# A second shared-expert chunk computed ahead of the routed experts

## The chip, the cores and the metric

One core of a Trainium2 chip runs the whole program in one launch. The metric is device time in microseconds: the kernel before takes 676.31 us, the median of three runs (676.27 to 676.91). Below, PE is TensorE, DVE is VectorE, ACT is ScalarE, POOL is GpSimd and SP is SyncE, the queue that issues most loads.

## The reference, cut to what matters

Two layers run over 2048 tokens of width 256: attention over heads, a mixture of experts, a state-space block (called the scan here), and a gated MLP, each behind a layer norm and with a residual. The change lies in the mixture of experts alone:

```python
x = hidden_states.reshape(-1, h)                 # 2048 x 256, normed
scores = softmax(x @ gate_weight.T)              # 8 experts
topk_w, topk_idx = top_k(scores, 2)              # two per token, weights normed to 1
g = silu(x @ w_gate[e].T) * (x @ w_up[e].T)      # expert width 176
y = sum over the two experts of weight * (g @ w_down[e].T)
y = y + (silu(x @ sw_gate.T) * (x @ sw_up.T)) @ sw_down.T   # shared expert, width 352
```

Every token goes through the shared expert, and through two of eight routed ones. The sum of both, added to x, is what the next layer norm reads.

## The kernel before

Every float product is computed as three matmuls (`mm3`, lines 388 to 390): each operand is split into a high part, which ACT copies, and a low part, which DVE subtracts. So a value on its way from one product to the next passes ACT (Silu, then the high copy) and DVE (the multiplication, then the low part).

The 2048 tokens are four chunks of 512 (`NC` = 4), each of four tiles of 128 rows (`TPC`). The shared expert's hidden width of 352 is three pieces of 128, 128 and 96, so there are twelve steps n = 3 * chunk + piece. One step is an **up pair** on PE (`up(n)`: gate and up product, 12 matmuls of 512 columns), `silu(n)` and `high(n)` on ACT, `mult(n)` and `low(n)` on DVE. When the three pieces of a chunk are there, PE runs `down(c)`: four tiles of nine matmuls, each of which DVE adds to the residual X (`add_shared(c)`, four additions). The output of a down tile alternates between two banks, so its third tile waits until the first has been added.

Each engine runs its own program in written order and waits on semaphores. What stands in a row there, around the change:

- PE: the shared steps 0 and 1, the counting of tokens per expert (L1864, L1866), step 2, then two lane passes (L1874, 16 small matmuls each) that turn slots into row numbers, `down(0)`, and after a wait for four additions (`s_sadd`, `SHARED_FIRST * TPC`) the 39 routed expert tiles.
- DVE: a chain of small steps from the token counts to slots (L1642 to L1660), the comparisons `in_tile`, `in_lane` and `in_row` (L1664, L1670, L1676) that the lane passes multiply, the row numbers `row_i` (L1693), and between them the DVE half of the shared steps and `placed_low(i)`, which makes the low part of the routed experts' weights.
- ACT: the Silu and high copies, and `rows_by_lane` (L1345), which makes half of `in_row`.
- POOL: 39 gathers of token rows (`gx`, L1233), which wait for `row_i`; after the experts 32 gathers of expert rows (`xs`, L1241), two per token tile.

`SHARED_FIRST` = 1 chunk of the shared expert stands ahead of the routed experts. The other three follow them: PE runs the up pairs 3 to 11, with `down(c)` after the second up pair of the next chunk; DVE's `shared` has in its row the low parts of the scan's input weights (`split_low`, at n = 5 and 6), the eight steps that add chunk 0's expert rows to X (`combine`, L749, at n = 8), and the layer norm of chunk 0 (`norm_moments` at n = 9, `norm_scale` at n = 11), with which the scan begins. `combine` runs over the four tiles of the chunk for the first expert, then for the second, and waits at each tile for both of its gathers.

Of the kernel before, what the change touches and what calls it, by code (L numbers as in the profile page):

```python
# [45 lines left out]
def build_program(nc, x, consts, wq, bq, wkv, bkv, gate_t, w_gu_t, w_down_t, sw_gu_t, sw_down_t, w_in, conv_w,  # L46
# [4 lines left out]
    with ExitStack() as ctx:  # L51
# [266 lines left out]
        LOADS_B = LOADS_A  # L318
# [10 lines left out]
        def placed_low(dve, i):  # L329
            high, low, _ = placed[i]  # L330
            dve.wait_ge(s_phi, i + 1)
            nc.vector.tensor_tensor(low, low.bitcast(F32), high.bitcast(F32), ALU.subtract).then_inc(s_elo, 1)
# [22 lines left out]
        def wait_staged(eng, n):  # L355
            eng.wait_ge(s_wld[n % 2], 16 * (dmas_before[n] + len(loads[n])))

        def need(eng, semaphore, value):

            if not isinstance(value, int) or value > 0:  # L360
                eng.wait_ge(semaphore, value)

        def split_high(act, n):
            wait_staged(act, n)
            for high, _, _, part in loads[n]:
                if n == W_OUT:
                    act.wait_ge(s_cload, 16 * 6)
                    for m in range(DI // P):
                        last = nc.scalar.activation(part[:, m, :], part[:, m, :], ACT.Copy, scale=nw[:, m:m + 1])
                    last.then_inc(s_wscaled, 1)  # L370
                    act.wait_ge(s_wscaled, 1)
                    act.wait_ge(s_sdn, NT)
                last = nc.scalar.activation(high, part, ACT.Copy)
            last.then_inc(s_whi, 1)

        def split_low(eng, builder, n):
            wait_staged(eng, n)
            eng.wait_ge(s_whi, n + 1)
            for high, low, _, part in loads[n]:
                last = builder.tensor_tensor(low, part, high.bitcast(F32), ALU.subtract)  # L380
            last.then_inc(s_wolo if n == W_OUT else s_wlo, 1)
# [8 lines left out]
            return nc.tensor.matmul(o, al, bh, start=False, stop=last)  # L390


        SHARED_FIRST = 1
        UNROLL = 8
        LOOPED = 4 + (SLOT_TILES - 5) // UNROLL * UNROLL
        INV_HD = float(HD) ** -0.5
# [869 lines left out]
        def norm_sqrt(act, n):  # L1266
            part = slice(n % NC * TPC, (n % NC + 1) * TPC)
            act.wait_ge(s_var, n + 1)
            nc.scalar.activation(std[:, part], var[:, part], ACT.Sqrt).then_inc(s_std, 1)

        def norm_high(act, n):
            for k in range(KT):
                act.wait_ge(s_xT, KT * n + k + 1)
                nc.scalar.activation(xTh[:, n % NC, k, :], norm_bank(n, k)[:], ACT.Copy).then_inc(s_xTh, 1)

        @block.scalar
        def _(act):
# [65 lines left out]
            def rows_by_lane():  # L1343
                act.wait_ge(s_inv, 1)
                a(in_row[:, :, :, 0, :], in_tile[:], ACT.Copy, scale=own_lane[:]).then_inc(s_inrow, 1)  # L1345

            def silu(n):
                m = FS_TILES[n % 3][1]
                act.wait_ge(s_up, n + 1)
                need(act, s_shl, n - 2)  # L1350
                a(s_act[n % 3][0:m, :], banks[n % 2][0:m, :], ACT.Silu).then_inc(s_sact, 1)

            def high(n):
                m = FS_TILES[n % 3][1]
                act.wait_ge(s_sh, n + 1)
                need(act, s_sdn, n // 3 * TPC)
                a(shh[0:m, n % 3, :], s_act[n % 3][0:m, :], ACT.Copy).then_inc(s_shh, 1)

            def shared(first, end):
                silu(3 * first)  # L1360
                for n in range(3 * first + 1, 3 * end):
                    silu(n)
                    high(n - 1)
                    if n == 1:
                        rows_by_lane()
                    if n in (5, 6):
                        split_high(act, LOADS_B + n - 5)
                    if n == 10:
                        norm_sqrt(act, 2 * NC)
                if end == NC:  # L1370
                    norm_high(act, 2 * NC)
                high(3 * end - 1)

            shared(0, SHARED_FIRST)

# [21 lines left out]
            def store_rows(j, u):  # L1397
                act.wait_ge(s_yo, j + 1)
                act.dma_start(ys_dram[bass.ds(j * P, P), :], yo[u % 2][:]).then_inc(s_yst[u % 2], 16)
# [29 lines left out]
            store_rows(j, j)  # L1429
            shared(SHARED_FIRST, NC)  # L1430
            if upto < 3:
# [45 lines left out]
        def norm_scale(dve, n):  # L1477

            norm_rstd(dve, n)
            for i in range(TPC):  # L1480
                norm_rows(dve, n, i)
# [10 lines left out]
        def _(dve):  # L1492
            v = nc.vector
# [79 lines left out]
            def link(ins):  # L1573
                step[0] += 1
                ins.then_inc(s_route, 1)
                dve.wait_ge(s_route, step[0])
# [40 lines left out]
            def mult(n):  # L1617
                m = FS_TILES[n % 3][1]
                dve.wait_ge(s_sact, n + 1)
                v.tensor_tensor(s_act[n % 3][0:m, :], s_act[n % 3][0:m, :], banks[2 + n % 2][0:m, :], ALU.mult).then_inc(s_sh, 1)  # L1620

            def low(n):
                m = FS_TILES[n % 3][1]
                dve.wait_ge(s_shh, n + 1)
                v.tensor_tensor(shl[0:m, n % 3, :], s_act[n % 3][0:m, :], shh[0:m, n % 3, :].bitcast(F32),
                                ALU.subtract).then_inc(s_shl, 1)

            def add_row_tile(t):
                dve.wait_ge(s_sdn, t + 1)
                v.tensor_tensor(X[:, t, :], X[:, t, :], banks[5 + t % 2][:, 0:DM], ALU.add).then_inc(s_sadd, 1)  # L1630

            def add_shared(c):
                for t in range(c * TPC, (c + 1) * TPC):
                    add_row_tile(t)
# [23 lines left out]
            link(v.tensor_scalar(lane_i[:], slot_i[:], P - 1, None, ALU.bitwise_and))  # L1658
            link(v.tensor_copy(lane_f, lane_i[:]))
            link(v.tensor_tensor(base_f, split_slot[:, 0], lane_f, ALU.subtract))  # L1660
            dve.wait_ge(s_xst, 16 * NC)
            by_tile = [P, NT, SLOT_TILES]
            for k in range(TOPK):
# [12 lines left out]
                last = v.tensor_tensor(in_row[:, k, :, 1, :], in_tile[:, k],  # L1676
                                       bc(chunk_no[:].rearrange("p (t o) -> p t o", o=1), by_tile), ALU.mult)
            last.then_inc(s_inrow, 1)
            mult(2)
            low(1)  # L1680
            mark_lanes(1)
            low(2)
            je = [1, SLOT_TILES, E]
# [9 lines left out]
            v.tensor_copy(row_i[:], row_f[:, 1, :]).then_inc(s_row, 1)  # L1693
            placed_low(dve, 3)
            add_shared(0)
            placed_low(dve, 4)

            def shared(first, end):
                mult(3 * first)
                for n in range(3 * first + 1, 3 * end):  # L1700
                    if n == 11:
                        norm_scale(dve, 2 * NC)
                    mult(n)
                    if n % 3 == 1 and n // 3 > first:
                        add_shared(n // 3 - 1)
                    low(n - 1)
                    if n in (5, 6):
                        split_low(dve, v, LOADS_B + n - 5)
                    if n == 8:
                        for k in range(TOPK):  # L1710
                            for t in range(TPC):
                                combine(dve, t, k)
                    if n == 9:
                        dve.wait_ge(s_comb, TPC)
                        norm_moments(dve, 2 * NC)
                dve_rest(dve, 2 * NC)
                low(3 * end - 1)
                add_shared(NC - 1)
# [39 lines left out]
            hidden_low(j, j)  # L1758
            shared(SHARED_FIRST, NC)
            if upto < 3:  # L1760
# [20 lines left out]
        def _(pe):  # L1781
# [60 lines left out]
            def down(c):  # L1842
                pe.wait_ge(s_shl, 3 * (c + 1))
                for i in range(TPC):
                    t = c * TPC + i
                    need(pe, s_sadd, t - 1)
                    for k, (_, m) in enumerate(FS_TILES):
                        cols = slice(i * P, (i + 1) * P)
                        last = mm3(banks[5 + t % 2][:, 0:DM], shh[0:m, k, cols], shl[0:m, k, cols], sdh[0:m, k, :], sdl[0:m, k, :],
                                   k == 0, k == 2)  # L1850
                    last.then_inc(s_sdn, 1)

            def shared(n, first):
                up(n)
                if n % 3 == 1 and n // 3 > first:
                    down(n // 3 - 1)
# [9 lines left out]
                last = mm(rank[:, (t + 1) * E:], ones_b[:], bc(picked[:, t:t + 1, :], [P, NT - t, E]), start=False, stop=t == NT - 1)  # L1866
            last.then_inc(s_rank, 1)
            shared(2, 0)

            pe.wait_ge(s_inrow, 2)  # L1870
            for k in range(TOPK):
# [3 lines left out]
                              in_row[:, k, t].rearrange("p two j -> p (two j)"), start=k + t == 0, stop=k * NT + t == TOPK * NT - 1)  # L1875
            last.then_inc(s_rowp, 1)
            down(0)

            pe.wait_ge(s_elo, 4)
            pe.wait_ge(s_slots, 1)  # L1880
            pe.wait_ge(s_sadd, SHARED_FIRST * TPC)

# [69 lines left out]
            pe.wait_ge(s_yo, SLOT_TILES)  # L1952
            for n in range(3 * SHARED_FIRST, 3 * NC):
                shared(n, SHARED_FIRST)
            pe_norm(pe, 2 * NC)
# [49 lines left out]
```

## Time and profile before

| | |
|---|---|
| median of three runs | 676.31 us |
| the profiled execution's own time | 678.21 us |
| its span | 676.3 us |
| busy: PE, DVE, ACT, POOL | 83%, 67%, 45%, 30% of the span |
| mean granted clock of PE | 0.929 of full |

A busy share is a mean over stages with different limits. The expert stage begins at 112.67 us of the span and the shared expert's later chunks at 223.33 us; what the change is worth lies in the stretches just before the one and just after the other.

### The profile page before, as it was taken

The numbers are of one execution on the slowest core, as the hardware profiler recorded it, in microseconds if no ns is written. First come the engines' busy times: TensorE is split into PE (matmuls) and PEld (weight loads), VectorE is DVE, ScalarE is ACT, GpSimd is POOL, SyncE is SP. The second block draws the span as 40 slices with busy tenths as digits, with TensorE's granted clock in tenths as the row PEclk, the third lists the DMA queues.
The fourth block names the chain that finished last, engine by engine and source line by source line (L and its number), as shares of the span: only waits on it lengthen the run. The fifth ranks groups of instructions, "written<-read, shape, count | busy, mean of one in ns | idle before, by whom it ended". The sixth has DMA issues, their size and how long they took to land. (4 is left out here: it accounts for less than half of the span.)

```text
span 676.3 us, 9742 instructions
## 1 busy us (share of the span) xinstructions
PE 564.3 (83%) x3111; PEld 455.9 (67%) x3112; DVE 456.4 (67%) x942; ACT 302.3 (45%) x644; POOL 205.7 (30%) x164
## 2 busy tenths in 40 slices
PE   1922937999999998779897599999997988899997
PEld 1921526888878776657675456677776766889897
DVE  5989898444334374978864599999996757455331
ACT  2561631444445424667677533344445534234220
POOL 1076005333331332514000398888740000000000
PEclk9975887999889998899998799999997989899999
DMA  8300601233222421201000000000050000000001
GB/s 306 103 0 31 182 0 52 90 94 109 78 88 75 142 70 48 62 10 55 0 1 0 0 1 1 1 0 0 0 186 1 0 1 0 1 31 1 32 1 63
DMA packets 23156, 32.42 MB, mean 48 GB/s; under 512 B 3857, under 2 KB 18673, under 8 KB 23121
## 3 DMA queue, kind: packets, MB, share of 16 engines
q1 hardware_dynamic: 14096, 17.55, 7.9%
q0 software_dynamic: 3408, 9.31, 4.9%
q10 hardware_dynamic: 5616, 5.11, 2.2%
q8 instruction: 20, 0.33, 0.2%
q14 instruction: 16, 0.12, 0.1%
HBM read 22.66 MB, written 9.31 MB: 47 GB/s over the span
## 5 line engine op out<-in xcount | busy, mean ns | idle before, releaser
L1233 POOL DMA_INDIRECT gx<-normed_rows,row_i x39 | 38.6, 989 | 101.9 <-PE bank L1890 59.5
L1776 PE MATMUL bank<-K,xhat 128*128 128x128 f32 x128 | 24.8, 333 | 41.2 <-DVE xhat L1466 41.1
L1241 POOL DMA_INDIRECT xs<-slots_out,slot_i x32 | 37.1, 1159 | 69.2 <-DVE X L749 39.2
L388 PE MATMUL bank<-xTh,w1h 128*128 128x512 f32 x128 | 52.8, 412 | 4.0 <-DVE xTl L1488 4.0
L1061 DVE TENSOR_TENSOR stage<-stage,bank 128x512 f32<-128x512 f32 x32 | 22.0, 687 | 44.3 <-ACT stage L1018 44.3
L720 POOL TENSOR_TENSOR R<-K,dts 128x1024 f32<-128x1024 f32 x16 | 32.1, 2009 | 64.6 <-DVE dts L831 64.6
L389 PE MATMUL bank<-xTl,w1h 128*128 128x512 f32 x128 | 50.5, 394 | 0.0
L390 PE MATMUL bank<-xTh,w1l 128*128 128x512 f32 x128 | 50.4, 394 | 0.0
L1776 PEld LDWEIGHTS bank<-K,xhat 128*128 128x128 f32 x128 | 18.2, 165 | 47.4 <-issue 40.0
L1018 ACT ACTIVATE stage<-bank 128x512 f32<-128x512 f32 x32 | 19.1, 598 | 68.0 <-PE bank L390 68.0
L772 DVE SCALAR_TENSOR_TENSOR cv<-xin,cw,cv 128x512 f32<-128x512 f32 x48 | 35.8, 745 | 12.3 <-ACT cv L578 12.2
L388 PE MATMUL bank<-w2h,hh 128*128 128x256 f32 x128 | 37.3, 291 | 2.6 <-DVE w2l L1057 2.6
L1723 DVE TENSOR_TENSOR gxl<-bank,gxh 128x256 fp32r<-128x256 f32 x39 | 16.5, 424 | 31.8 <-ACT gxh L1379 31.8
L389 PE MATMUL bank<-w2l,hh 128*128 128x256 f32 x128 | 36.9, 289 | 0.0
L524 PEld LDWEIGHTS bank<-xdt,Mt 128*128 128x128 f32 x256 | 30.7, 192 | 9.3 <-issue 7.7
L390 PE MATMUL bank<-w2h,hl 128*128 128x256 f32 x128 | 36.9, 288 | 0.0
L388 PE MATMUL bank<-guh,gxh 128*128 x78 | 29.5, 379 | 6.8 <-DVE gxl L1723 6.8
L1729 DVE TENSOR_TENSOR eg<-e_act,bank 128x176 f32<-128x176 f32 x39 | 13.2, 337 | 27.5 <-ACT e_act L1384 24.6
L388 PEld LDWEIGHTS bank<-xTh,w1h 128*128 128x128 f32 x128 | 24.4, 191 | 10.7 <-DVE xTl L1488 4.6
L524 PE MATMUL bank<-xdt,Mt 128*128 128x64 f32 x256 | 30.6, 273 | 1.3 <-DVE ya L935 1.3
L907 DVE TENSOR_TENSOR Mt<-Em,CBm 128x1024 f32<-128x1024 f32 x16 | 27.2, 1702 | 4.8 <-ACT Em L692 3.0
L516 PE MATMUL bank<-R,K 128*128 128x512 f32 x64 | 30.1, 593 | 0.0
(292 smaller groups left out, 1842.4 us busy)
## 6 DMA issues: line engine op xcount, KB each, us to landing
slots_out<-yo ACTq DMA_DIRECT2D x39, 128.0 KB, 1.7
gul<-in_w_gu_t SPq DMA_DIRECT2D x4, 704.0 KB, 9.0
X<-in_x SPq DMA_DIRECT2D x4, 512.0 KB, 6.5
normed_rows<-xhat SPq DMA_DIRECT2D x4, 512.0 KB, 3.6
w_raw<-in_w_t SPq DMA_DIRECT2D x4, 512.0 KB, 5.5
out<-X SPq DMA_DIRECT2D x4, 512.0 KB, 2.9
stage<-in_w_in SPq DMA_DIRECT2D x2, 644.0 KB, 4.9
d1l<-in_w_down_t SPq DMA_DIRECT2D x2, 512.0 KB, 5.7
```

Of the source, the lines that this page charges most:

```text
L388: nc.tensor.matmul(o, ah, bh, start=first, stop=False)
L389: nc.tensor.matmul(o, ah, bl, start=False, stop=False)
L390: return nc.tensor.matmul(o, al, bh, start=False, stop=last)
L516: last = nc.tensor.matmul(banks[1 + i][:], after, R[b][:, half_, :].rearrange("p h l -> p (h l)"), start=True, stop=True)
L524: last = nc.tensor.matmul(banks[3][:, h * HP:(h + 1) * HP], Mt[b][:, h, :], xdt[b][:, h, :], start=True, stop=True)
L720: g.tensor_tensor(R[b][:], bc(tri.rearrange("p (o l) -> p o l", o=1), full), bc(dts[:, 2, one, :].rearrange("p o h -> p h o"), full), ALU. ...
L772: v.scalar_tensor_tensor(cv[n % 3][:], xin[n % 3][:, k:k + CH], cw[:, m, k:k + 1], cv[n % 3][:], ALU.mult, ALU.add).then_inc(s_conv, 1)
L907: nc.vector.tensor_tensor(Mt[b][:], Em[:], bc(CBm[b][:].rearrange("p (o l) -> p o l", o=1), [P, NH, P]), ALU.mult).then_inc(s_Mt, 1)
L1061: v.tensor_tensor(h_act[n % 3][:], h_act[n % 3][:], banks[2 + n % 2][:], ALU.mult).then_inc(s_hm, 1)
L1233: g.indirect_dma_start(gx[j % 4][:], None, xn_dram, bass.IndirectOffsetOnAxis(row_i[:, j:j + 1], 0)).then_inc(s_gx[j % 4], 16)
L1241: g.indirect_dma_start(got[t % 4][:, k, :], None, ys_dram, bass.IndirectOffsetOnAxis(slot_i[:, k, t:t + 1], 0)).then_inc(s_got[t % 4], 16)
L1776: last = nc.tensor.transpose(norm_bank(n, k)[:, i * P:(i + 1) * P], xhat[:, c * TPC + i, k * P:(k + 1) * P], ident)
```

## The change

`SHARED_FIRST` becomes 2: chunk 1 of the shared expert (steps 3 to 5, `down(1)`, `add_shared(1)`) stands ahead of the routed experts, and only chunks 2 and 3 follow them. On PE the up pairs 3 and 4 stand before the lane passes, the up pair 5 and `down(1)` after `down(0)`; the routed experts wait for eight additions instead of four. On ACT `silu(2)` and `high(1)` stand ahead of `rows_by_lane`. On DVE `mult(2)` and `low(1)` move ahead of `in_tile`, and the work of chunk 1 stands between `add_shared(0)` and the first expert step. After the experts the weight split, the combination and the norm moments each stand at another n.

```diff
-        SHARED_FIRST = 1
+        SHARED_FIRST = 2
...
             def shared(first, end):
                 silu(3 * first)
                 for n in range(3 * first + 1, 3 * end):
-                    silu(n)
-                    high(n - 1)
-                    if n == 1:
+                    if n == 3:
+                        high(n - 1)
+                        silu(n)
+                    else:
+                        silu(n)
+                        high(n - 1)
+                    if n == 2:
                         rows_by_lane()
-                    if n in (5, 6):
-                        split_high(act, LOADS_B + n - 5)
+                    if n in (7, 8):
+                        split_high(act, LOADS_B + n - 7)
...
             link(v.tensor_tensor(base_f, split_slot[:, 0], lane_f, ALU.subtract))
+            mult(2)
+            low(1)
             dve.wait_ge(s_xst, 16 * NC)
...
             last.then_inc(s_inrow, 1)
-            mult(2)
-            low(1)
             mark_lanes(1)
             low(2)
...
             placed_low(dve, 3)
             add_shared(0)
+            mult(3)
+            mult(4)
+            low(3)
+            mult(5)
+            low(4)
             placed_low(dve, 4)
+            low(5)
+            add_shared(1)
...
                     low(n - 1)
-                    if n in (5, 6):
-                        split_low(dve, v, LOADS_B + n - 5)
-                    if n == 8:
+                    if n in (7, 8):
+                        split_low(dve, v, LOADS_B + n - 7)
+                    if n == 9:
                         for k in range(TOPK):
                             for t in range(TPC):
                                 combine(dve, t, k)
-                    if n == 9:
+                    if n == 10:
                         dve.wait_ge(s_comb, TPC)
                         norm_moments(dve, 2 * NC)
...
             last.then_inc(s_rank, 1)
             shared(2, 0)
+            shared(3, 1)
+            shared(4, 1)
 
             pe.wait_ge(s_inrow, 2)
...
             last.then_inc(s_rowp, 1)
             down(0)
+            shared(5, 1)
+            down(1)
 
             pe.wait_ge(s_elo, 4)
```

DVE ahead of the lane passes, before the change; `s_act` with `bank` is a `mult`, `shl` a `low`, and the last two rows here are the second lane comparison and `low(2)`:

```order
L1660 TENSOR_TENSOR split_slot<-split_slot 128x32
L1664 TENSOR_TENSOR in_tile<-split_slot,tile_base 128x624 x2
L1670 TENSOR_TENSOR in_lane<-split_slot,lane_no 128x2048
L1676 TENSOR_TENSOR in_row<-in_tile,chunk_no 128x16x39 x2
L1620 TENSOR_TENSOR s_act<-s_act,bank 96x512
L1625 TENSOR_TENSOR shl<-s_act,shh 128x512
L1670 TENSOR_TENSOR in_lane<-split_slot,lane_no 128x2048
L1625 TENSOR_TENSOR shl<-s_act,shh 96x512
```

The same place on DVE with the change:

```order
L1664 TENSOR_TENSOR split_slot<-split_slot 128x32
L1624 TENSOR_TENSOR s_act<-s_act,bank 96x512
L1629 TENSOR_TENSOR shl<-s_act,shh 128x512
L1670 TENSOR_TENSOR in_tile<-split_slot,tile_base 128x624 x2
L1676 TENSOR_TENSOR in_lane<-split_slot,lane_no 128x2048
L1682 TENSOR_TENSOR in_row<-in_tile,chunk_no 128x16x39 x2
L1676 TENSOR_TENSOR in_lane<-split_slot,lane_no 128x2048
L1629 TENSOR_TENSOR shl<-s_act,shh 96x512
```

`mult(2)` and `low(1)` moved from behind `in_row` to ahead of `in_tile`; the second `in_lane` has the same work ahead of it as before.

DVE from the row numbers to the first expert step (`gxl`), before the change; `gul` and `d1l` are two of the `placed_low`, `X` the additions:

```order
L1693 CAST row_i<-row_f 128x39
L332 TENSOR_TENSOR gul<-gul,guh 128x1408
L1630 TENSOR_TENSOR X<-X,bank 128x256 x4
L332 TENSOR_TENSOR d1l<-d1l,d1h 128x1024
L1723 TENSOR_TENSOR gxl<-bank,gxh 128x256
```

The same place on DVE with the change:

```order
L1697 CAST row_i<-row_f 128x39
L332 TENSOR_TENSOR gul<-gul,guh 128x1408
L1634 TENSOR_TENSOR X<-X,bank 128x256 x4
L1624 TENSOR_TENSOR s_act<-s_act,bank 128x512 x2
L1629 TENSOR_TENSOR shl<-s_act,shh 128x512
L1624 TENSOR_TENSOR s_act<-s_act,bank 96x512
L1629 TENSOR_TENSOR shl<-s_act,shh 128x512
L332 TENSOR_TENSOR d1l<-d1l,d1h 128x1024
L1629 TENSOR_TENSOR shl<-s_act,shh 96x512
L1634 TENSOR_TENSOR X<-X,bank 128x256 x4
L1734 TENSOR_TENSOR gxl<-bank,gxh 128x256
```

Three `mult`, three `low` and four more additions now stand ahead of the first `gxl`, and `d1l` stands between the last two `low`.

DVE after the experts, from the additions of chunk 1 to the norm's `rstd`, before the change; `X` from `xs,gates` is `combine`, `stats`, `mv` and `var` are the norm moments:

```order
L1630 TENSOR_TENSOR X<-X,bank 128x256 x4
L1625 TENSOR_TENSOR shl<-s_act,shh 128x512
L1620 TENSOR_TENSOR s_act<-s_act,bank 96x512
L1625 TENSOR_TENSOR shl<-s_act,shh 128x512
L749 SCALAR_TENSOR_TENSOR X<-xs,gates,X 128x256 x8
L1620 TENSOR_TENSOR s_act<-s_act,bank 128x512
L1625 TENSOR_TENSOR shl<-s_act,shh 96x512
L1443 BN_STATS stats<-X 128x6 x4
L1448 BN_AGGR mv<-stats 128x2 x4
L1453 TENSOR_SCALAR var<-mv 128x4
L1620 TENSOR_TENSOR s_act<-s_act,bank 128x512
L1630 TENSOR_TENSOR X<-X,bank 128x256 x4
```

The same place on DVE with the change, where the only additions ahead of `rstd` are those of chunk 2:

```order
L380 TENSOR_TENSOR wil<-stage,wih 128x1288
L1624 TENSOR_TENSOR s_act<-s_act,bank 128x512
L1629 TENSOR_TENSOR shl<-s_act,shh 96x512
L749 SCALAR_TENSOR_TENSOR X<-xs,gates,X 128x256 x8
L1624 TENSOR_TENSOR s_act<-s_act,bank 128x512
L1634 TENSOR_TENSOR X<-X,bank 128x256 x4
L1629 TENSOR_TENSOR shl<-s_act,shh 128x512
L1447 BN_STATS stats<-X 128x6 x4
L1452 BN_AGGR mv<-stats 128x2 x4
L1457 TENSOR_SCALAR var<-mv 128x4
L1462 RECIPROCAL rstd<-std 128x4
```

`combine` now stands right ahead of the `mult` and the additions of chunk 2, and the norm moments stand behind those additions and the `low` that follows them, instead of ahead of them.

## Rows read from the trace of the kernel before

**Rows 1.** Timeline of PE before the experts: start us, us, what, [idle before <-releaser].
```profile
90.69 0.48 PE L388 MATMUL bank<-xTh,sguh 128*96 128x512 f32 x1 [2.48 <-DVE s_act L1620]
...
101.12 1.22 PE L1874 MATMUL bank<-in_row,in_lane 128*128 128x78 bf16 x16 [7.39 <-DVE in_row L1676]
104.52 1.22 PE L1874 MATMUL bank<-in_row,in_lane 128*128 128x78 bf16 x16 [2.17 <-DVE in_lane L1670]
105.54 0.56 PE L388 MATMUL bank<-sdh,shh 128*128 128x256 f32 x1
...
112.67 0.63 PE L1890 MATMUL bank<-K,gx 128*128 128x128 f32 x4 [0.75 <-DVE X L1630]
```

**Rows 2.** Timeline of DVE before the experts.
```profile
95.90 1.53 DVE L1664 TENSOR_TENSOR in_tile<-split_slot,tile_base 128x624 bf16<-128x624 f32 x2
...
100.98 0.68 DVE L1620 TENSOR_TENSOR s_act<-s_act,bank 96x512 f32<-96x512 f32 x1
...
102.18 2.28 DVE L1670 TENSOR_TENSOR in_lane<-split_slot,lane_no 128x2048 bf16<-128x2048 f32 x1
...
106.29 0.18 DVE L1691 COPY row_f<-bank 128x39 f32<-128x39 f32 x1
...
108.36 0.41 DVE L1630 TENSOR_TENSOR X<-X,bank 128x256 f32<-128x256 f32 x1
...
111.96 0.42 DVE L1630 TENSOR_TENSOR X<-X,bank 128x256 f32<-128x256 f32 x1 [0.65 <-PE bank L390]
112.30 1.22 DVE L332 TENSOR_TENSOR d1l<-d1l,d1h 128x1024 fp32r<-128x1024 f32 x1
```

**Rows 3.** Windows by stretch: us, busy (x count) by engine, PEclk, DMA share, GB/s.
```profile
96.00:97.00 1.00, 0.00 (x0) 0.00 (x0) 1.00 (x2) 0.00 (x0) 0.00 (x0) 0.53 0.00 0
...
167.00:175.00 8.00, 7.71 (x30) 6.80 (x30) 1.94 (x5) 2.17 (x6) 1.13 (x2) 0.57 0.21 66
...
191.00:196.00 5.00, 4.47 (x19) 4.04 (x20) 0.98 (x3) 1.18 (x4) 0.44 (x1) 0.66 0.18 56
...
241.00:242.00 1.00, 1.00 (x9) 0.94 (x9) 0.35 (x2) 0.00 (x0) 0.00 (x0) 1.00 0.00 0
```

**Rows 4.** Timeline of PE after the experts: first matmuls of steps, and one in the scan.
```profile
223.33 0.50 PE L388 MATMUL bank<-xTh,sguh 128*128 128x512 f32 x1 [0.47 <-ACT yo L1395]
...
231.68 0.39 PE L388 MATMUL bank<-xTh,sguh 128*128 128x512 f32 x1
...
237.21 0.28 PE L388 MATMUL bank<-sdh,shh 128*128 128x256 f32 x1
...
241.77 0.40 PE L388 MATMUL bank<-xTh,sguh 128*96 128x512 f32 x1
...
256.04 0.40 PE L388 MATMUL bank<-xTh,sguh 128*96 128x512 f32 x1
...
284.74 0.80 PE L388 MATMUL bank<-wih,xTh 128*128 128x512 f32 x1 [3.63 <-DVE dts L849]
```

**Rows 5.** Timeline of ACT: the first shared Silu after the experts, and the norm's root.
```profile
226.38 0.60 ACT L1351 ACTIVATE s_act<-bank 128x512 f32<-128x512 f32 x1 [3.10 <-PE bank L390]
...
258.24 0.20 ACT L1269 ACTIVATE std<-var 128x4 f32<-128x4 f32 x1
```

**Rows 6.** Timeline of DVE after the experts.
```profile
241.97 0.42 DVE L1630 TENSOR_TENSOR X<-X,bank 128x256 f32<-128x256 f32 x1 [0.65 <-PE bank L390]
...
246.58 3.25 DVE L749 SCALAR_TENSOR_TENSOR X<-xs,gates,X 128x256 f32<-128x256 f32 x8
...
250.94 1.40 DVE L1443 BATCH_NORM_STATS2 stats<-X 128x6 f32<-128x256 f32 x4
...
252.66 0.17 DVE L1453 TENSOR_SCALAR var<-mv 128x4 f32<-128x4 f32 x1
...
256.96 0.69 DVE L1625 TENSOR_TENSOR shl<-s_act,shh 128x512 fp32r<-128x512 f32 x1 [0.30 <-ACT shh L1357]
```

**Rows 7.** Timeline of POOL: the eighth of the gathers of expert rows.
```profile
238.15 1.22 POOL L1241 DMA_INDIRECT xs<-slots_out,slot_i  x1 [0.30 <-issue]
```

## The prediction

> **What bounds the kernel now.** The page's busy shares say little, since each stage has its own limit, so I read the timelines of the two stages that the change touches, engine by engine, PE first: the bracket behind a row names what PE waited for. Ahead of the experts PE is not the bound. The first lane pass comes after 7.39 us of idle time, which DVE's `in_row` ends, the second after 2.17, ended by `in_lane`, and the experts begin when DVE's fourth addition is there [rows 1]. DVE works through its row without a stop as far as the row numbers: the copy that reads the second lane pass starts with nothing to wait for [rows 2]. So DVE's order sets this stage. Then the windows, for the clock: it went from its upper level (2.4 GHz, shown as 1.00) to the lower (1.2 GHz, 0.5) around 96, PE being idle in front of the first lane pass [rows 1, 3]. After the experts it is the other way round: from 223.33 to 241.77 the up pairs and the down tiles follow each other with no bracket but the first 0.47 [rows 4]. There PE is the bound, and work taken away is time saved, until something else is late. What that is decides the change.
>
> **Units.** Five up pairs run from 223.33 to 237.21 [rows 4]: 13.88 / 5 = 2.78 each. Four down tiles take 237.21 to 241.77, 4.56, or 1.14 each; with their last addition 5.18 (to 241.97 + 0.42) [rows 4, 6]. At the low clock `down(0)` with its last addition took 105.54 to 112.38, 6.84 [rows 1, 2]: 1.66 more. A Silu starts 3.05 after its up pair [rows 4, 5]. `mult` and `low` follow each other at 0.60 (the two from 100.98 to 102.18, 1.20) [rows 2]; a high copy is taken as such a step too, 0.63 from its share of the 1.6 below.
>
> **Part 1, in the gap (free).** Up pair 3 follows up pair 2: 90.69 + 2.78 = 93.5 to 96.3. Up pair 4 needs `mult(2)`, which now starts at 95.90, where `in_tile` started [rows 2], so it runs 96.5 to 99.3. Both lie in the 7.39 us gap: 5.56 us of PE time at no cost. The price is on DVE: `mult(2)` and `low(1)` ahead of `in_tile` push the first lane pass by 1.20, to 102.3. But the same two steps are gone from behind `in_row`, so the second `in_lane` still starts at 102.18, the second lane pass at 104.52, and the row numbers are ready as before. The gathers on POOL behind them move by nothing. If this cover goes, the price is at most those 1.20 us.
>
> The clock here is open from both sides. PE now idles 3.0 us (99.3 to 102.3) ahead of the lane pass. The row of the 2.48 us wait shows a 512-column matmul at 0.48, the one of the 3.63 us wait at 0.80, low clock [rows 1, 4]. The nearer row, 2.48 by 0.5 against 0.63, is the one that kept it; I take the full clock for `down(0)`. Then its third tile waits for the first addition, which cannot start before 108.36 on DVE's row: 108.36 + 0.41 + two tiles of 1.14 + 0.42 = 111.5, against 112.4 before. If the low clock stays, nothing of this 0.9 comes. The Trainium skill ("TensorE: Matmul & The Clock Gate", section "HAM oscillation — how this bites in real kernels") says that matmuls in bursts with waits between them fall back to half rate and pay for warming up again, and that joining them keeps the rate; by it the joined up pairs help here, and the sum would be the 0.9 better that I take, while the new waits below would cost what I charge.
>
> **Part 2, ahead of the experts (costs).** Behind `add_shared(0)` on DVE, at 111.5, comes `mult(3)`, to 112.1, and only then may the up pair 5 start, as it overwrites the banks that `mult(3)` reads. Up pair 5: 112.1 to 114.9. `silu(5)` at 112.1 + 3.05 = 115.15, 0.60 long; `mult(5)` to 116.35; `high(4)` stands behind `silu(5)` on ACT and is ready by then; `low(4)` to 117.0; `placed_low(4)` 1.22 [rows 2] to 118.2, with `high(5)` beneath it; `low(5)` to 118.9. `down(1)` waits for that: PE idles 114.9 to 118.9, 4.0 us, queued behind the wait are all routed experts, and no other matmul can fill it. Waits of 3.63 and 7.39 were followed by low-clock matmuls [rows 1, 4], so `down(1)` takes 6.84: to 125.75. The experts' first transpose came 0.29 after the last addition (112.67 against 112.38) [rows 1, 2]; so it comes at 126.05 instead of 112.67. **Cost 13.4 us** (11.7 with `down(1)` at the full clock; 14.3 if `down(0)` is slow too). The gathers of the first expert rows land meanwhile, but they were not what the first transpose waited for, so that is worth nothing. `placed_low(4)` stood just ahead of the first `gxl` and beside the copy that this step waits for, so its move gains nothing either.
>
> **Part 3, after the experts (gains).** PE loses three up pairs and a down, 3 x 2.78 + 4.56 = 12.9 us. The chain that the scan waits for is chunk 0's norm, and it hangs on `combine`. In before's times: up pairs 6 to 10 end at 237.2, and down tiles 8 and 9 follow. `combine` waits for the gathers of four tiles; the eighth is issued at 238.15 [rows 7], and no DMA moved anything from 241.0 [rows 3], so I take 241.0 for its landing. One step of `combine` is 3.25 / 8 = 0.41 [rows 6]. The order is all tiles for the first expert, then all for the second, so one step and four more follow: 243.05. Before, `combine` began at 246.58, long after the gathers; now they are what is late. Then `mult(10)` to 243.65 and the first addition to 244.1. PE's down tile 10 waits for that with idle time since about 239.5, 4.6 us, so again I charge the low clock: two tiles and the addition are 2.3 + 1.66, 248.1. From the down's end to the end of the next `low` it took 256.04 to 257.65, 1.6 [rows 4, 6]: 249.7. The norm moments, 250.94 to 252.83, 1.9 [rows 6], were hidden beneath PE and are now on this path: 251.6. The root follows, at 251.65 instead of 258.24 [rows 5]. **Gain 6.6 us** (8.25 at the full clock). The weight splits moved from n = 5 and 6 to 7 and 8 stay beneath the up pairs and the gathers. What comes later, the scan and the MLP, follows the root and shifts with it.
>
> If the gathers landed before DVE gets to them, the bound is DVE's own row: `silu(9)` starts at 223.33 + 3 x 2.78 + 3.05 = 234.7, and it, `mult(9)` and `low(8)` at 0.60 each lead to 236.5; `combine` would end at 239.75 and the gain would be 9.9. If the eighth gather took 2 us longer, it would be 4.6.
>
> **The sum.** 13.4 - 6.6 = 6.8 us slower. The profiled execution took 678.21 us over a span of 676.3, so it lies 1.9 above the median, and I put the difference on the median: 676.31 + 6.8 = 683.1 us.
>
> One thing stays that no step settles: in the expert stage the clock fell in two stretches, 167 to 175 (mean 0.57) and 191 to 196 (0.66) [rows 3]. At half rate a us of work is half done, so they lost 8 x 0.43 = 3.4 and 5 x 0.34 = 1.7. The shifted stage may keep, lose or gain such a stretch, up to 5.1 us either way.
>
> **Rivals.**
> - Only PE's own time counts (faster). Then the change is worth the two up pairs in the gap: 12.9 saved, 2.78 + 4.56 = 7.3 added, 5.6 gained: 670.8. For it: PE without a break from 223.33, and the 7.39 us gap [rows 1, 4]. It decides if the DVE and ACT steps between the up pair 5 and `down(1)`, and `combine`, keep ahead of PE. Against it: four DVE steps and a weight part stand there in a row, and the gather issue at 238.15 [rows 7].
> - Full clock in both new waits: 11.7 - 8.25 = 3.45, 679.8. For it: 2.48 us of idle time kept the clock. Against it: the new waits are 4.0 and 4.6.
> - One or both low-clock stretches of the experts vanish, and with them 3.4 to 5.1: 678.0 to 679.7; with the full clock besides, 674.7 to 676.4, no change. For it: nothing ties them to these steps. Against: nothing in the change removes the waits there.
> - The reverse, another such stretch or the low clock in `down(0)` too: 684.0 to 688.
>
> **How the numbers follow.** The forecast, 681.5 to 684.5, has 0.45; the full clock, 678 to 681.5, 0.22; the longer case, up to 688, 0.13; no change, 0.10; faster, 0.10, most of it PE's own time. A measurement here tells 0.2%, 1.35 us, from no change. So faster 0.10, same 0.10, slower 0.80. The range is 676.5 to 688: it leaves out the faster cases and little else.
>
> **What would show it.** In the changed profile: both up pairs ahead of the first lane pass, that pass near 102.3 and the second still near 104.5; a PE wait of about 4 us on `shl` ahead of `down(1)`, and the first expert transpose near 126; a `combine` that waits for `xs` gathers; a PE wait of 4 to 5 us on `X` inside `down(2)`; the norm's root about 28.3 us after the first up pair behind the experts (34.9 before). The forecast is wrong if the expert start moves by less than 10 us, or if the root comes 10 us or more nearer to that up pair.

## The result and the profile after

Over 20 runs of each the changed kernel takes 683.02 us (median), the kernel before 677.08: a ratio of 1.0093, 95% interval 1.0069 to 1.0117, so 4.7 to 7.9 us slower. A later set gave 1.0103 (1.0068 to 1.0138). Single runs of either kernel spread over about 10 us, so single steps are read from the profiles, stage by stage, and not from total times. The profiled execution of the changed kernel has a span of 683.2 us, 6.9 more than before:

| stage | before | after | difference |
|---|---|---|---|
| start to the third up pair (step 2) | 90.69 | 92.68 | +1.99 |
| to the first expert transpose | 21.98 | 35.82 | +13.84 |
| expert stage, to the first up pair behind it | 110.66 | 113.95 | +3.29 |
| to the root of the scan's norm | 34.91 | 26.47 | -8.44 |
| to the end | 418.06 | 414.28 | -3.78 |

Only the second and the fourth row hold work that the change moves. Their sum is 5.4 us; the other three make 1.5 together. Of the 1.99, 0.9 is PE reaching its upper clock later, near 21 us, and 1.1 a load of weights (`d1l`) for which ACT waited 2.60 instead of 0.76. In the expert stage and behind the root PE's mean granted clock goes with the time: 0.95 before and 0.92 after in the one, 0.95 and 0.97 in the other.

PE ahead of the experts in the changed kernel answers to [rows 1] (timeline: start us, us, what, [idle before <-releaser]):

```profile
92.68 0.48 PE L388 MATMUL bank<-xTh,sguh 128*96 128x512 f32 x1 [2.48 <-DVE s_act L1624]
...
98.63 0.51 PE L388 MATMUL bank<-xTh,sguh 128*128 128x512 f32 x1 [0.16 <-DVE s_act L1624]
...
104.30 0.91 PE L1887 MATMUL bank<-in_row,in_lane 128*128 128x78 bf16 x16 [2.66 <-DVE in_row L1682]
106.51 1.22 PE L1887 MATMUL bank<-in_row,in_lane 128*128 128x78 bf16 x16 [1.30 <-DVE in_lane L1676]
107.53 0.56 PE L388 MATMUL bank<-sdh,shh 128*128 128x256 f32 x1
...
114.96 0.47 PE L388 MATMUL bank<-xTh,sguh 128*96 128x512 f32 x1 [1.11 <-DVE s_act L1624]
...
121.72 0.50 PE L388 MATMUL bank<-sdh,shh 128*128 128x256 f32 x1 [3.74 <-DVE shl L1629]
...
128.50 0.63 PE L1905 MATMUL bank<-K,gx 128*128 128x128 f32 x4 [0.72 <-DVE X L1634]
```

The idle time ahead of the first lane pass is 2.66 instead of 7.39, and the second pass comes 13.83 after the third up pair, as before (104.52 - 90.69). What is new is below it: 1.11 ahead of the up pair 5, 3.74 ahead of `down(1)`. DVE shows what `down(1)` waits for, and answers to [rows 2]:

```profile
118.64 0.68 DVE L1624 TENSOR_TENSOR s_act<-s_act,bank 96x512 f32<-96x512 f32 x1 [2.34 <-ACT s_act L1351]
119.24 0.68 DVE L1629 TENSOR_TENSOR shl<-s_act,shh 128x512 fp32r<-128x512 f32 x1
119.84 1.22 DVE L332 TENSOR_TENSOR d1l<-d1l,d1h 128x1024 fp32r<-128x1024 f32 x1
120.98 0.68 DVE L1629 TENSOR_TENSOR shl<-s_act,shh 96x512 fp32r<-96x512 f32 x1
```

`mult(5)`, `low(4)`, the weight part and `low(5)` stand in a row, and PE starts as the last one ends. The windows (us, busy (x count) of PE, PEld, DVE, ACT, POOL, then PEclk, DMA share, GB/s) show the lower clock in both downs:

```profile
104.00:111.00 7.00, 5.40 (x48) 5.22 (x49) 6.60 (x12) 0.00 (x0) 1.80 (x1) 0.55 0.01 2
111.00:121.00 10.00, 5.87 (x34) 4.50 (x32) 5.51 (x10) 2.37 (x4) 3.28 (x4) 0.97 0.18 52
121.00:125.00 4.00, 3.29 (x15) 3.29 (x16) 1.08 (x3) 0.00 (x0) 0.00 (x0) 0.60 0.00 0
```

After the experts, PE, DVE and ACT of the changed kernel, to be laid beside [rows 4], [rows 5] and [rows 6]:

```profile
242.45 0.80 PE L388 MATMUL bank<-xTh,sguh 128*128 128x512 f32 x1 [0.47 <-ACT yo L1399]
...
258.96 0.28 PE L388 MATMUL bank<-sdh,shh 128*128 128x256 f32 x1
...
263.23 0.39 PE L388 MATMUL bank<-sdh,shh 128*128 128x256 f32 x1 [1.97 <-DVE X L1634]
...
260.18 2.07 DVE L749 SCALAR_TENSOR_TENSOR X<-xs,gates,X 128x256 f32<-128x256 f32 x5 [0.28 <-DMA xs<-slots_out,slot_i]
...
267.00 1.40 DVE L1447 BATCH_NORM_STATS2 stats<-X 128x6 f32<-128x256 f32 x4
...
268.92 0.20 ACT L1269 ACTIVATE std<-var 128x4 f32<-128x4 f32 x1 [1.26 <-DVE var L1457]
```

PE has lost three up pairs and a down, 12.9 us, but the root comes only 8.44 earlier: the down waits for X, X for `combine`, and the root itself now waits for the norm moments. The first pair is at the lower clock: its first matmul takes 0.80, where it took 0.50 before, and the five pairs took 16.51 instead of 13.88.

### The profile page after: what moved, and what is told of

The parts are those of the page before. It is cut to its first block and busy times, and to the rows that moved or that the text cites. A ratio compares the mean times of both kernels' runs of the same rounds, so it can differ in the third digit from the quotient of the medians.

```text
span 683.2 us, 9742 instructions
## 1 busy us (share of the span) xinstructions
PE 567.5 (83%) x3111; PEld 458.0 (67%) x3112; DVE 456.7 (67%) x942; ACT 302.4 (44%) x644; POOL 204.6 (30%) x164
## 5 line engine op out<-in xcount | busy, mean ns | idle before, releaser
L1734 DVE TENSOR_TENSOR gxl<-bank,gxh 128x256 fp32r<-128x256 f32 x39 | 16.5, 424 | 34.7 <-ACT gxh L1383 34.7
```

## The experiments

Theory, from the prediction: the up pairs in the gap are free, what stands behind it costs its own time plus a wait for a row of vector steps, and the gain behind the experts is capped by `combine`. First rival: PE's own time alone counts. Second rival: the loss is low-clock stretches elsewhere.

**The gap undone.** The up pairs 3 and 4 stand behind `down(0)`:

```diff
-            shared(3, 1)
-            shared(4, 1)
...
             down(0)
+            shared(3, 1)
+            shared(4, 1)
             shared(5, 1)
```

Expected: 

> The changed kernel with one part undone: the up pairs 3 and 4 stand behind down(0) instead of ahead of the lane passes. If the gap hides their PE time, as predicted, they now cost it: the experts start later than in the changed kernel by 5.56 us of two pairs, less the 1.1 us that the up pair 5 waited for mult(3) there, so 4.5; the way from the third up pair (the row of 2.48 us idle time) to the first expert transpose is 35.8 in the changed kernel and should be 40.3, and the idle time ahead of the first lane pass is again near 7.4. About 687.5 us. Rival, that only the vector chain sets the start of the experts and PE's work lies beside it: no change against the changed kernel, 683. Rival, that the change's loss is clock stretches in other stages: this way unchanged too.

Measured: 688.98 us, ratio 1.0182 (1.012 to 1.0245). PE in its timeline:

```profile
91.36 0.74 PE L388 MATMUL bank<-xTh,sguh 128*96 128x512 f32 x1 [2.48 <-DVE s_act L1624]
...
103.06 1.22 PE L1885 MATMUL bank<-in_row,in_lane 128*128 128x78 bf16 x16 [7.15 <-DVE in_row L1682]
...
124.00 0.39 PE L388 MATMUL bank<-sdh,shh 128*128 128x256 f32 x1 [3.74 <-DVE shl L1629]
...
130.77 0.63 PE L1905 MATMUL bank<-K,gx 128*128 128x128 f32 x4 [0.72 <-DVE X L1634]
```

The idle time is 7.15 again, and the experts start 39.41 after the third up pair (at 91.36) instead of 35.82: 3.6 later, against 4.5 expected. So the gap does hide work, and a start set by the vector chain alone falls. The missing 0.9 is mostly `down(0)`, which was back at the upper clock sooner here: 3.29 from its first to its third tile, against 3.99. The total is 5 to 6 us above that of the changed kernel, more than the stage explains, but its interval is over 8 us wide; the stage is what tells.

**The weight part behind the last low.** `placed_low(4)` and `low(5)` change places in DVE's row:

```diff
-            placed_low(dve, 4)
             low(5)
+            placed_low(dve, 4)
             add_shared(1)
```

Expected: 

> The changed kernel with the weight part placed_low(4) behind low(5) instead of ahead of it. If down(1) waits for DVE's row, as predicted, the PE wait ahead of down(1) falls from 3.74 by the 1.15 us of that weight part, to 2.6, and the way from the third up pair to the first expert transpose from 35.8 to 34.7 (less by up to 1.3 more if the shorter wait keeps the clock at its upper level in down(1)). Rival, that PE's own work or the copies on ACT set the start of the experts: the wait stays at 3.7.

Measured: 681.98 us, ratio 1.0058 (1.0022 to 1.0093).

```profile
122.14 0.39 PE L388 MATMUL bank<-sdh,shh 128*128 128x256 f32 x1 [2.79 <-DVE shl L1629]
...
128.93 0.63 PE L1905 MATMUL bank<-K,gx 128*128 128x128 f32 x4 [0.72 <-DVE X L1634]
```

The wait fell by 0.95, and the start of the experts to 34.38 (the third up pair was at 94.55), 1.44 earlier; the other 0.5 is `down(0)`, which had more of the upper clock here, so that the up pair 5 started 21.76 after the third pair and not 22.28. A us of vector work in that row is nearly a us of PE's wait, which the first rival has no place for. The wait of 2.79 still left `down(1)` as long, 6.79 to the transpose.

**PE kept busy in the wait.** 14 matmuls that nobody reads, into a free bank:

```diff
             shared(5, 1)
+            for i in range(14):
+                mm(banks[4][:], sguh[:, i % KT, 0:P], xTh[:, 0, i % KT, :], start=True, stop=True)
             down(1)
```

Expected: 

> The changed kernel with 14 matmuls of 512 columns whose results nobody reads, into a free bank, between the up pair 5 and down(1), so that PE is busy in that wait. If the idle time made the clock fall, down(1) runs at the upper level and takes 5.2 us with its last addition instead of 6.5, and the experts start 1.3 earlier, 34.5 after the third up pair. The 14 matmuls take 3.2 of the 3.74 and delay nothing. Rival, that the clock falls by itself at that time: down(1) stays at 6.5.

Measured: 680.58 us, ratio 1.006 (1.0027 to 1.0093).

```profile
119.66 0.39 PE L388 MATMUL bank<-sdh,shh 128*128 128x256 f32 x1 [0.48 <-DVE shl L1629]
...
124.93 0.63 PE L1907 MATMUL bank<-K,gx 128*128 128x128 f32 x4 [0.72 <-DVE X L1634]
```

From the down to the transpose it takes 5.27, against 6.78 (121.72 to 128.50) in the changed kernel, and the start comes at 34.25. So 1.5 us of the cost is the clock that falls in the wait. The Trainium skill ("TensorE: Matmul & The Clock Gate", section "HAM oscillation — how this bites in real kernels") says that matmul bursts with waits between them start at half rate again; this pair of rows agrees.

This profile also had the upper clock in the first pairs behind the experts, and so shows that stage as I had worked it out. Its DVE, PE and ACT there:

```profile
249.26 0.48 DVE L749 SCALAR_TENSOR_TENSOR X<-xs,gates,X 128x256 f32<-128x256 f32 x1 [0.70 <-DMA xs<-slots_out,slot_i]
251.87 2.07 DVE L749 SCALAR_TENSOR_TENSOR X<-xs,gates,X 128x256 f32<-128x256 f32 x5 [2.13 <-DMA xs<-slots_out,slot_i]
...
254.92 0.58 PE L388 MATMUL bank<-sdh,shh 128*128 128x256 f32 x1 [4.59 <-DVE X L1634]
...
262.41 0.20 ACT L1269 ACTIVATE std<-var 128x4 f32<-128x4 f32 x1 [1.25 <-DVE var L1457]
```

`combine` waits 2.83 for the gathers, PE 4.59 for X inside `down(2)`, whose next matmul at 0.58 is at the lower clock, and the root comes 28.32 after the first pair (at 234.09). In the profile with the gap undone the five pairs took 15.47 (240.42 to 255.89), between the 13.92 here and the 16.51 of the changed kernel. There the wait is 3.60, the next matmul is slow too, and the root comes 28.59 after the first pair:

```profile
240.42 0.50 PE L388 MATMUL bank<-xTh,sguh 128*128 128x512 f32 x1 [1.01 <-ACT yo L1399]
...
255.89 0.29 PE L388 MATMUL bank<-sdh,shh 128*128 128x256 f32 x1
...
261.81 0.47 PE L388 MATMUL bank<-sdh,shh 128*128 128x256 f32 x1 [3.60 <-DVE X L1634]
...
269.01 0.20 ACT L1269 ACTIVATE std<-var 128x4 f32<-128x4 f32 x1 [1.26 <-DVE var L1457]
```

**combine behind the additions.** In DVE's row `combine` follows `low(9)`, right ahead of the norm moments:

```diff
-                    if n == 9:
+                    if n == 10:
                         for k in range(TOPK):
                             for t in range(TPC):
                                 combine(dve, t, k)
-                    if n == 10:
                         dve.wait_ge(s_comb, TPC)
```

Expected: 

> The changed kernel with combine behind the additions of chunk 2 and low(9), right ahead of the norm moments. If combine held up mult(10), the additions and so down(2), as predicted, the PE wait on X inside down(2) goes (1.97 us in the changed kernel's profile), and the gathers are no longer waited for. The root then comes about 25 us after the first up pair behind the experts instead of 26.5: PE's five pairs 13.9, down(2) 4.6, copy and low 1.3, combine 3.3, moments 1.9. Rival, that PE alone bounds this stage: the root does not move.

Measured: 683.11 us, ratio 1.0077 (1.0046 to 1.0109).

```profile
239.12 0.65 PE L388 MATMUL bank<-xTh,sguh 128*128 128x512 f32 x1 [1.70 <-ACT yo L1399]
...
254.60 0.29 PE L388 MATMUL bank<-sdh,shh 128*128 128x256 f32 x1
...
258.88 0.40 PE L388 MATMUL bank<-xTh,sguh 128*96 128x512 f32 x1
...
266.63 2.31 PE L1786 MATMUL bank<-K,xhat 128*128 128x128 f32 x8 [4.81 <-DVE xhat L1470]
...
265.62 0.20 ACT L1269 ACTIVATE std<-var 128x4 f32<-128x4 f32 x1 [4.55 <-DVE var L1457]
```

`down(2)` runs 254.60 to 258.88 without a wait: it was `combine` that held it. The root is at 26.5, not at 25; the five pairs took 15.48 here, 1.6 more than at the upper clock, which is the difference. And it is no gain in the total: the wait has moved, to 4.81 ahead of the norm's transposes. On that the expectation was too narrow.

**The vector part alone.** The kernel before with `mult(2)` and `low(1)` ahead of `in_tile` (and `silu(2)`, `high(1)` ahead of `rows_by_lane`):

```diff
+            mult(2)
+            low(1)
             dve.wait_ge(s_xst, 16 * NC)
...
             last.then_inc(s_inrow, 1)
-            mult(2)
-            low(1)
```

Expected: 

> The kernel before with the small vector part alone: silu(2) and high(1) ahead of rows_by_lane, mult(2) and low(1) ahead of in_tile. The first lane pass comes 1.2 us later, the second and the start of the experts do not move (22.0 us from the third up pair to the first expert transpose, as before). Total unchanged, 676 to 678. Rival, that the lane passes are on the path: 1.2 us slower in that stage.

Measured: 676.6 us, ratio 0.9987 (0.9947 to 1.0027). In its timeline the first lane pass has 8.61 of idle time ahead of it, 1.22 more than before, and the first transpose comes 22.1 after the third up pair (92.55 to 114.65), against 21.98. Nothing of it is on the path.

The profiled execution took 683.93 us, the longest of its ten, and had the lower clock in the first pairs behind the experts, where the program is that of the kernel before:

```profile
225.45 0.79 PE L388 MATMUL bank<-xTh,sguh 128*128 128x512 f32 x1 [0.47 <-ACT yo L1395]
...
242.07 0.28 PE L388 MATMUL bank<-sdh,shh 128*128 128x256 f32 x1
...
263.09 0.20 ACT L1269 ACTIVATE std<-var 128x4 f32<-128x4 f32 x1
```

The five pairs took 16.62 instead of 13.88, and the root came 37.64 after the first of them instead of 34.91, later by as much.

**PE kept busy ahead of the lane passes.** 11 matmuls that nobody reads, behind `shared(4, 1)`. Expected: 

> The changed kernel with 11 matmuls of 512 columns whose results nobody reads, into a free bank, in the 2.7 us that PE still idles ahead of the first lane pass. If that idle time is why down(0) ran at the lower clock in the changed kernel (my step had it at the upper), down(0) now runs at the upper one, up pair 5 starts 21.4 us after the third up pair instead of 22.3, and the experts 0.9 earlier. Rival, that the idle time between the two lane passes and the small matmuls in them make it fall anyway: no change, 22.3.

Measured: 682.15 us, ratio 1.0086 (1.0037 to 1.0135). The windows, and one row of DVE:

```profile
96.00:104.00 8.00, 8.00 (x31) 6.25 (x30) 6.81 (x12) 3.71 (x6) 0.00 (x0) 0.84 0.00 0
104.00:108.00 4.00, 3.77 (x44) 3.02 (x44) 4.00 (x5) 0.37 (x1) 0.00 (x0) 1.00 0.00 0
108.00:116.00 8.00, 5.59 (x41) 4.89 (x41) 5.97 (x15) 0.63 (x1) 5.07 (x4) 1.00 0.17 51
...
98.51 0.68 DVE L1624 TENSOR_TENSOR s_act<-s_act,bank 96x512 f32<-96x512 f32 x1 [1.00 <-ACT s_act L1351]
```

`down(0)` now has the upper clock. In the changed kernel the clock was at 1.00 up to 104.5, in the first lane pass, and at 0.50 from 105, before the 1.30 us between the passes began:

```profile
104.50:105.00 0.50, 0.50 (x16) 0.50 (x12) 0.50 (x1) 0.00 (x0) 0.00 (x0) 0.77 0.00 0
```

So the idle time ahead of the lane passes was why it fell, and not the one between them. The gain did not come: in this execution the third up pair itself ran at the lower clock after its 2.48 us wait (0.74 its first matmul), its Silu was late, and `mult(2)`, which the change put into DVE's chain to the lane passes, waited 1.00 for it. So the up pair 5 started 22.64 after the third pair. From the second lane pass to the up pair 5 it took 7.85 instead of 8.45, and the experts started 36.16 after the third pair, not 0.9 earlier than 35.82. For the clock this profile answers the question; for the time it is inconclusive.

**Only what the gap hides.** The kernel before with the vector part of the run above, the up pairs 3 and 4 with their Silu ahead of the experts, and their two `mult` between the additions of chunk 0; all else of chunk 1 stays behind the experts:

```diff
             shared(2, 0)
+            up(3)
+            up(4)
...
             placed_low(dve, 3)
-            add_shared(0)
+            add_row_tile(0)
+            mult(3)
+            add_row_tile(1)
+            mult(4)
+            add_row_tile(2)
+            add_row_tile(3)
...
-            for n in range(3 * SHARED_FIRST, 3 * NC):
+            for n in range(5, 3 * NC):
```

Expected: 

> The kernel before with only what the gap hides: the up pairs 3 and 4 with their Silu and mult ahead of the lane passes and beside down(0), everything else of chunk 1 behind the experts as before (SHARED_FIRST stays 1). By the theory that the loss comes from the up pair 5, down(1) and the wait between them, the experts start as before (22.0 after the third up pair, the two mult in DVE's idle time between the additions), and the root comes 5.56 us earlier after the first pair behind the experts, 29.4 instead of 34.9; the gathers, landed about 17.7 after that pair, are just in time. About 671 us, ratio 0.992. Rival, that the gathers or PE's clock take it back: 676. Rival, that anything of chunk 1 ahead of the experts delays them: the experts start later by 1 to 3 us and the total is 673 to 675.

Measured: 675.82 us against 678.36 before, ratio 0.995 (0.9914 to 0.9985): faster than both kernels, by 0.5% over the kernel before where 0.8% was expected.

```profile
113.76 0.97 PE L1901 MATMUL bank<-K,gx 128*128 128x128 f32 x4 [0.72 <-DVE X L1634]
...
224.70:228.70 4.00, 3.99 (x10) 2.64 (x11) 0.69 (x1) 0.63 (x1) 0.00 (x0) 0.50 0.86 272
228.70:232.70 4.00, 4.00 (x15) 3.10 (x14) 1.42 (x3) 2.29 (x3) 1.62 (x2) 0.76 0.31 111
...
235.81 0.28 PE L388 MATMUL bank<-sdh,shh 128*128 128x256 f32 x1
...
256.84 0.21 ACT L1269 ACTIVATE std<-var 128x4 f32<-128x4 f32 x1
```

The experts start 22.23 after the third up pair, as before. The root comes 32.13 after the first pair behind them (at 224.71), 2.8 earlier than before instead of 5.5: those first pairs ran at the lower clock, which the profile of the kernel before does not have there. The three pairs took 11.10 (224.71 to 235.81), 2.77 more than three fifths of 13.88, and without that the root would stand at 29.4, as expected. Against the 37.64 of the kernel with the vector part alone, whose pairs were slow too, the root is 5.5 earlier. So the two pairs are worth their time, and in this profile the clock took half of it back.

The changed kernel run again beside these: 

> The changed kernel itself beside the others on the same chip: 683 us, 0.9% slower than before; 35.8 us from the third up pair to the first expert transpose where the clock falls in down(0) and down(1), 34 where it stays in one of them; the root 26.5 to 28.3 after the first pair behind the experts.

 Measured: 683.98 us; 35.68 to the first transpose, 26.44 to the root.

## Why the prediction was right, and which steps missed

The time, 683.1 forecast and 683.02 measured, is closer than its steps are, and part of that is luck. The forecast stands on 676.31, the median of three runs; over 20 runs the kernel before takes 677.08, so the difference is 5.9 us where 6.8 was forecast. Nor does a measurement here tell 1.35 us from no change, as the prediction says: with 20 runs of each the interval is 3.2 us wide.

- **The pairs in the gap.** Right: the up pair 4 starts 5.95 after the third pair (5.8 forecast), the first lane pass 11.6 (11.6), the second unmoved. The gap undone costs 3.6 us of start.
- **`down(0)` at the upper clock.** Wrong. I chose the nearer of two rows for the idle time ahead of the lane pass; the clock fell after 2.66 us of it, and up pair 5 started 22.28 after the third pair instead of 21.4. The step that failed is that choice; its other end, 0.9, is what was measured. The length of a wait does not settle it: 2.66 is nearer still to the 2.48 of the row that I chose, and in four of the other runs that same wait of 2.48 was followed by the lower clock.
- **The wait ahead of `down(1)`.** Right: 3.74 (4.0), released by `low(5)`. `down(1)` to the transpose took 6.78 (7.13): the lower clock, as charged, for a little less of it. Together the start of the experts moved by 13.84 (13.4; 14.3 with the slow `down(0)`).
- **The gain behind the experts.** The cap is right, its size is not: 8.44, not 6.6. The step that failed is PE's wait of 4.6 us in `down(2)` and the lower clock in it, and behind it the upper clock that I took for the five pairs ahead of it without saying so. The wait was 1.97, and the upper clock followed it, because the pairs ahead of it ran slow and PE arrived late itself; `combine`, bound by the gathers, ended at nearly the same place, 19.80 after the first pair against 19.85 in the run that kept PE busy. In that run, with fast pairs, the wait is 4.59 and the root at 28.32, where I had 28.3. So slow pairs cost the root nothing there: it came 1.85 us earlier with them. Of the six profiles that have `combine` where the change put it, the four whose five pairs took 16.5 to 16.7 have the root at 26.44 to 26.78, and the two with faster pairs, 13.92 and 15.47, have it at 28.32 and 28.59. The 8.44 lays a stage with slow pairs beside one with fast pairs. With the upper clock in both, 34.91 against 28.32, the gain is 6.6, as forecast; with slow pairs in both (37.64 before) it is 10.9 to 11.2, more than the 10 that I named as a sign of being wrong.
- **The rest.** I left the clock of the other stages at zero, within 5.1 either way. In the two profiles it came to +1.5. So the steps say 5.4 where I said 6.8, and my 1.4 too much was made good, by luck, by a term that I had set to nothing.

Of the rivals, PE's time alone falls with three runs: a weight part moved behind the last `low` in DVE's row shortens PE's wait by 0.95, `combine` moved frees `down(2)`, and matmuls added to PE in the wait make the start earlier. The lower clock elsewhere moves single profiles by several us (the expert stage 109.2 to 114.0 in these), but the stages that the change touches account for 5.4 us by themselves.

Two things stay open. The first is what sets the level in the first pairs behind the experts. Eight of the ten profiles have the lower clock in some part of them; the profile of the kernel before is one of the two without, so its stage of 34.91 may not be its usual one, nor the 8.44 the usual gain. The second is whether the change has a part in the stages that it does not touch. Both profiles of the changed kernel have 113.9 in the expert stage, its five variants 109.2 to 110.7, the kernel before and its two variants 110.7 to 111.0. Behind the root six of the seven profiles of the changed kernel and its variants have 414.3 to 415.2, and those of the kernel before and its two variants 417.7 to 418.9. No run here shows why.

## What to carry to other kernels

Work moved into an idle gap was free here only as far as the gap went; two up pairs fitted and paid, while what had to come with them to finish the chunk stood on the path with a chain of ACT and DVE steps that PE could not cover. Move the part that fits and leave the rest of the chunk where it was. And when a stage bound by PE loses work, look for the next thing that is late, here a gather, before its whole time is booked as gain.

## What the runs showed of the hardware

The clock can matter in the opposite sense to the expected one: with the first pairs behind the experts at the lower clock the root came after 26.47 us, with them at the upper clock after 28.32, since the faster PE then sat idle for 4.59 and the clock fell in that wait; the two down tiles behind it took 4.00 (254.92 to 258.92) instead of 2.24 (263.23 to 265.47). And a wait of 2.48 us ahead of the same up pair was followed by the upper clock in the profile after (0.48 for its first matmul) and by the lower in four other runs (0.74): the same wait does not always give the same level. Through the moved `mult(2)` that level can now reach DVE's chain, as the 1.00 us row shows (the two-pair version has the same 1.00); before, that step stood behind the comparisons.
